# Node units inside the edge loops of a two-layer message-passing kernel

## The edit

A unit of 512 nodes is handled inside the edge loops, once the loop has passed a half (`complete`) after which no receiver of the unit can come. The half is computed from the known distribution of the receivers, and the check that chooses the sorted path (`fits`) also tests it on the real receivers. Eleven units are `early`; the last two (512 and 106 nodes) are `late` and go through `finish0` and behind the second loop. In the first loop the unit's work is spread over seven steps, from 7 to 13 halves behind `complete`, and uses bank 3; the filter is therefore left with bank 2 alone. The second table's rows are kept in `sums[:, 1]` and stored by SyncE when its own loop is over. In the second loop a unit's output product, statistics and normalisation take steps 6 to 9, with ScalarE's table set changed to log and exp and back for each unit. Layer 1's copy of the edge directions moves from ACT to DVE. The directions are normalised, and the output weights made, inside the first loop. All loops over halves are written out. The path for unsorted receivers stays; ACT runs its 13 `unit_soft_log` steps and `all_roots` on either path, and DVE waits for their end ahead of the second loop.

```diff
+def all_halves(iterations, step, behind):
+
+    count = iterations * SLOTS
+    for n in range(count + behind):
+        step(Half(n, count))
...
+def complete_after(edges, nodes, halves):
+
+    whole = nodes // (UNIT_TILES * P)
+    ends = [edges / HALF * math.sqrt((u + 1) * UNIT_TILES * P / nodes) for u in range(whole)]
+    return [min(2 * math.ceil((e + 1.5) / 2), halves) for e in ends] + [halves]
...
+            u = early_at(h.rel - 9)
+            if u is not None:
+                unit_soft_log(dense0, u)
+            u = early_at(h.rel - 11)
+            if u is not None:
+                root(dense0, u)
...
-        for_halves(act, iterations, layer0, 2)
...
+        all_halves(iterations, layer0, 4)
...
+        for u in late:
+            unit_soft_log(dense0, u)
+        for u in late:
+            root(dense0, u)
+
+        for u in units:
+            unit_soft_log(dense0_any, u)
+        all_roots(dense0_any)
+        a.preload_act_table_set("silu_and_others")
...
+            u = early_at(h.rel - 8)
             if u is not None:
+                wait(act, dense1["moments"], u.upto())
+                a.preload_act_table_set("natural_log_exp_and_others")
+                root(dense1, u)
+                a.preload_act_table_set("silu_and_others")
+        all_halves(iterations, layer1, 1)
...
+        for n in range(SLOTS):
+            load_embedding(Half(n, halves))
+        store_units(units, s_rows, v_dram, table_rows, s_table)
+        for n in range(SLOTS, halves):
+            load_embedding(Half(n, halves))
+        store_units(units, s_done, out, out_rows, s_out)
+        sp.wait_ge(s_out, 16 * len(units))
...
-        pool.wait_ge(dense0["first"], last_unit + 1)
-        pool.wait_ge(s_norm, 2)
-        g.memset(sums[:, :, :], 0.0).then_inc(s_zeroed, 1)
-        table_stored(table1)
+        pool.wait_ge(s_table, 16 * len(units))
...
         def filter0(h):
             p = h.parity
-            b = h.before(2)
+            b = h.before(1)
             wait(pe, L0["msg"], b.upto())
             wait(pe, L0["soft"], h.upto())
-            products(filtB[p], HALF_CHUNKS, P, lambda j: hid[:, p, j * P:(j + 1) * P],
+            products(filtB[0], HALF_CHUNKS, P, lambda j: hid[:, p, j * P:(j + 1) * P],
                      Wf2_sb[:], 0).then_inc(L0["filt"], 1)
...
+        def first_unit(sm, u, out_bank):
+
+            wait(pe, L0["added"], complete[u.rel] if sm is dense0 else halves)
+            t_.matmul(out_bank[:, 0:u.cols], Wm1_sb[:], sums[:, 0, unit_cols(u)],
+                      start=True, stop=True).then_inc(sm["first"], 1)
+
+        def add_features(out_quads, u):
+
+            return t_.matmul(out_quads[0:u.rows, 0:u.tiles, :], ident[0:u.rows, 0:u.rows],
+                             x_sb[0:u.rows, u.rel * UNIT_TILES:u.rel * UNIT_TILES + u.tiles, :],
+                             start=False, stop=True, skip_group_check=True)
+
+        def second_unit(sm, u, out_quads):
+
+            wait(pe, sm["hidden"], u.upto())
+            pe.wait_ge(d_x, 16 * (FEATURE_LOADS + bool(nodes % P)))
+            products(out_quads, u.tiles, u.rows,
+                     lambda t: unit_hid[u.slot][:, t * P:t * P + u.rows], Wm2_sb[:], 1)
+            add_features(out_quads, u).then_inc(sm["second"], 1)
...
+            b = h.before(5)
+            if b.real():
+                window_sums(L0, b, 1)
             b = h.before(3)
             if b.real():
                 filter0(b)
-            b = h.before(5)
-            if b.real():
-                window_sums(L0, b, 1)
+            u = early_at(h.rel - 7)
+            if u is not None:
+                wait(pe, s_rows, u.upto(1))
+                first_unit(dense0, u, bank[3])
+            u = early_at(h.rel - 9)
+            if u is not None:
+                second_unit(dense0, u, quads[3])
+            u = early_at(h.rel - 11)
+            if u is not None and u is not early[-1]:
+                turn_new(dense0, u, bank[3])
+            u = early_at(h.rel - 12)
+            if u is not None and u is not early[-1]:
+                up_unit(dense0, u, quads[3])
+
+        def finish0():
+
+            a, b, c = early[-1], late[0], late[1]
+            first_unit(dense0, b, bank[0])
+            first_unit(dense0, c, bank[1])
+            turn_new(dense0, a, bank[3])
+            second_unit(dense0, b, quads[6])
+            second_unit(dense0, c, quads[7])
+            up_unit(dense0, a, quads[3])
+            turn_new(dense0, b, bank[0])
+            turn_new(dense0, c, bank[1])
+            up_unit(dense0, b, quads[6])
+            up_unit(dense0, c, quads[7])
...
+        def output_unit(sm, u, out_quads):
+
+            wait(pe, L1["added"], complete[u.rel] if sm is dense1 else halves)
+            pe.wait_ge(s_weights, 2)
+            for t in range(u.tiles):
+                first = (u.rel * UNIT_TILES + t) * P
+                for k, w in enumerate((W_outA, W_outB)):
+                    t_.matmul(out_quads[0:u.rows, t, :], sums[:, k, first:first + u.rows], w[:],
+                              start=(t == k == 0), stop=False, skip_group_check=True)
+            add_features(out_quads, u).then_inc(sm["second"], 1)
...
+            u = early_at(h.rel - 6)
+            if u is not None:
+                wait(pe, s_done, u.upto(2))
+                output_unit(dense1, u, quads[6 + u.slot])
...
+        then(v.tensor_scalar(lowest[:], pair_no[:], float(complete[0] // 2),
+                             float(UNIT_TILES * P), ALU.is_ge, ALU.mult))
+        for u in early[1:]:
+            then(v.tensor_scalar(is_bessel[:], pair_no[:], float(complete[u.rel] // 2),
+                                 float(UNIT_TILES * P), ALU.is_ge, ALU.mult))
+            then(v.tensor_tensor(lowest[:], lowest[:], is_bessel[:], ALU.add))
+        then(v.scalar_tensor_tensor(out=fits, in0=dst_f[:], scalar=lowest[0:pairs, :], in1=fits,
+                                    op0=ALU.is_ge, op1=ALU.mult))
+        v.tensor_reduce(fits_row[:], fits, AXES.X, ALU.min).then_inc(s_fits, 1)
...
+            v.tensor_copy(ways[p], dirT[:, :, :, :].rearrange("p a b c -> p (a b) c")
+                          [:, at(h.number(HALF_CHUNKS), HALF_CHUNKS), :])\
+                .then_inc(L1["ways"], 1)
...
+        def statistics(sm, u, source):
+
+            rows = slice(0, u.rows)
+            wait(dve, sm["second"], u.upto())
+            for t in range(u.tiles):
+                last = v.bn_stats(stats[rows, u.slot, t, :], source[rows, t, :])
+            last.then_inc(sm["stats"], 1)
+            wait(dve, sm["stats"], u.upto())
+            for t in range(u.tiles):
+                last = v.bn_aggr(mean_var[rows, u.rel, t, :], stats[rows, u.slot, t, :])
+            last.then_inc(sm["moments"], 1)
+
+        def normalise(u, source, scales, signal):
+
+            rows = slice(0, u.rows)
+            for t in range(u.tiles):
+                last = v.tensor_scalar(row_tile(u, t), source(t), mean_var[rows, u.rel, t, 0:1],
+                                       scales[rows, u.rel, t:t + 1], ALU.subtract, ALU.mult)
+            last.then_inc(signal, 1)
...
+        def copy_turned(sm, u, source):
+
+            wait(dve, sm["turned"], u.upto())
+            wait(dve, sm["product"], u.upto(2))
+            v.tensor_copy(unit_T[:, u.slot, 0:u.cols], source[:, 0:u.cols]).then_inc(sm["copied"], 1)
+
+        def copy_rows(sm, u, source):
+
+            wait(dve, sm["product"], u.upto())
+            v.tensor_scalar(table_rows(u), source[0:u.rows, 0:u.tiles, :], 1.0 / math.sqrt(MUL),
+                            None, ALU.mult).then_inc(s_rows, 1)
+
+        def clear_sums(u):
+
+            end = width if u is units[-1] else u.rel * UNIT_TILES * P + u.cols
+            v.memset(sums[:, 0, u.rel * UNIT_TILES * P:end], 0.0)
...
+        def finish0():
+
+            a, b, c = early[-1], late[0], late[1]
+            cap_unit(dense0, b, bank[0])
+            cap_unit(dense0, c, bank[1])
+            normed_unit(a, quads[3])
+            max_unit(dense0, b, bank[0])
+            max_unit(dense0, c, bank[1])
+            for u in units:
+                dve.sem_inc(dense0_any["capped"], 1)
+            copy_turned(dense0, a, bank[3])
+            statistics(dense0, b, quads[6])
+            statistics(dense0, c, quads[7])
+            copy_rows(dense0, a, quads[3])
+            normed_unit(b, quads[6])
+            normed_unit(c, quads[7])
+            copy_turned(dense0, b, bank[0])
+            copy_turned(dense0, c, bank[1])
+            copy_rows(dense0, b, quads[6])
+            copy_rows(dense0, c, quads[7])
+            for u in units:
+                dve.sem_inc(dense0_any["moments"], 1)
+            for u in late:
+                clear_sums(u)
...
+            if h.rel in (12, 14):
+                unit_directions(h.rel // 2 - 6)
+            if h.rel == 24:
+                output_weights()
...
+            u = early_at(h.rel - 8)
+            if u is not None:
```

(194 more changed lines are left out.)

255 lines of the change are left out of this document (75 added, 180 removed).

## The program it belongs to

```python
# layer 0
h = x @ W_lin.T
ef = shifted_softplus(gaussians(edge_weight) @ Wf1 + bf1) @ Wf2 + bf2      # 50 gaussians
agg = segment_sum(h[src] * ef, dst)
x = layernorm(x + shifted_softplus(agg @ Wm1 + bm1) @ Wm2 + bm2)
# layer 1
w = (silu(silu(emb(edge_weight) @ w0 + b0) @ w1 + b1) @ w2 + b2).reshape(-1, 4, 32)
xs, xv = x[:, :32] @ W_up0, einsum(x[:, 32:], W_up1)                       # the second table
m = messages(w, xs[src], xv[src], edge_attr / |edge_attr|)                 # 256 channels
x = layernorm(x + segment_sum(m, dst) @ (W_out0, W_out1) / scale)
```

## Baseline

| what | value |
|---|---|
| device time, median of 3 | 2148.76 us |
| the profiled execution: its own time, its span | 2146.51 us, 2144.6 us |
| busy share of the span: PE, DVE, POOL, ACT | 85%, 64%, 70%, 31% |
| chain that ended last: POOL, PE, issue | 52%, 21%, 19% |
| one gather of 128 rows on POOL: busy, idle before it | 0.94 us, 0.30 us |
| stretch 600 to 990 us (first loop): PE busy, granted clock | 308.57 of 390 us, 0.79 |
| stretch 1700 to 2040 us (second loop): PE busy, granted clock | 320.22 of 340 us, 0.95 |

### One profiled run, no edit

How to read it: one execution, slowest core, us unless ns; L and a number is a source line. 1 busy time by engine, 2 the same in 40 slices (tenths; PEclk the granted TensorE clock), 3 DMA queues, 4 the chain that set the end, 5 groups by cost and what they waited for, 6 DMA issues and landing times.

```text
span 2144.6 us, 34850 instructions
## 1 busy us (share of the span) xinstructions
PE 1828.1 (85%) x10138; PEld 1371.1 (64%) x10138; DVE 1364.5 (64%) x2905; ACT 664.7 (31%) x1195; POOL 1508.9 (70%) x1599
## 2 busy tenths in 40 slices
PE   6877877777788777877779999998999999999987
PEld 5665665666566565665457777676766776667666
DVE  6755555555555555555646767767676676776774
ACT  3644443444344444443551111111111111111115
POOL 4777777777777777777047777777777777777770
PEclk9788778788877878778878989999999899998998
DMA  7522223222222222222022222222222222222222
GB/s 210 139 79 83 78 79 82 78 79 82 78 83 78 78 82 78 80 81 63 9 79 53 56 56 56 56 56 56 56 56 56 56 56 56 55 56 55 56 54 63
DMA packets 105683, 152.31 MB, mean 71 GB/s; under 512 B 33982, under 2 KB 65490, under 8 KB 105546
## 3 DMA queue, kind: packets, MB, share of 16 engines
q0 software_dynamic: 50656, 103.11, 18.6%
q1 hardware_dynamic: 54652, 46.76, 7.2%
q10 hardware_dynamic: 336, 2.01, 0.3%
HBM read 138.53 MB, written 13.21 MB: 71 GB/s over the span
## 4 chain that ended last, share of the span: by engine, by line
POOL 52%; PE 21%; issue 19%; DVE 3%; DMA 2%; ACT 1%; SPq 1%; DVEq 0%; ACTq 0%; POOLq 0%
POOL sent L440 52%; PE bank L843 8%; PE bank L828 4%; PE bank L907 2%; PE bank L899 1%; PE bank L830 1%; PE bank L1012 1%; DMA unit_in<-in_x 1%; PE bank L795 1%; ACT h L722 1%; PE bank L981 1%; DVE msg L1180 1%; PE bank L787 1%; DMA sent<-up_table,senders 1%; DVE dot L1175 1%
## 5 line engine op out<-in xcount | busy, mean ns | idle before, releaser
L440 POOL DMA_INDIRECT sent<-up_table,senders x784 | 739.8, 944 | 267.0 <-issue 234.7
L440 POOL DMA_INDIRECT sent<-h_table,senders x784 | 741.5, 946 | 264.5 <-issue 238.3
L843 PE MATMUL bank<-onehot,msg 128*128 128x128 f32 x4704 | 735.6, 315 | 13.2 <-DVE sums L1126 7.3
L843 PEld LDWEIGHTS bank<-onehot,msg 128*128 128x128 f32 x4704 | 652.4, 219 | 116.3 <-issue 97.6
L828 PE MATMUL bank<-Wf_sb,hid 128*128 128x128 f32 x1568 | 286.6, 340 | 85.0 <-DVE hid L1142 84.7
L1152 DVE TENSOR_TENSOR msg<-bank,sent 128x512 f32<-128x512 f32 x196 | 135.4, 691 | 342.3 <-issue 172.8
L828 PEld LDWEIGHTS bank<-Wf_sb,hid 128*128 128x128 f32 x1568 | 246.9, 240 | 142.4 <-DVE hid L1142 92.9
L643 ACT ACTIVATE soft<-soft 128x512 f32<-128x512 f32 (+1 forms) x209 | 131.2, 628 | 567.0 <-DVE soft L1133 530.6
L828 PEld LDWEIGHTS bank<-w_sb,h 64*128 64x128 f32 x1568 | 192.2, 190 | 155.8 <-issue 130.9
L710 ACT ACTIVATE bank<-dirT 128x12 f32 (+1 forms) x196 | 35.9, 183 | 806.5 <-DVE msg L1184 806.5
L1113 DVE TENSOR_TENSOR onehot<-relT,bank 128x512 f32<-128x512 f32 x392 | 266.0, 679 | 24.1 <-PE bank L843 19.6
(11 more groups left out here) (135 smaller groups left out, 1345.0 us busy)
## 6 DMA issues: line engine op xcount, KB each, us to landing
basis<-in_edge_weight SPq DMA_DIRECT2D x196, 100.0 KB
sent<-h_table,senders POOLq DMA_INDIRECT x784
sent<-up_table,senders POOLq DMA_INDIRECT x784, 2.5
basis<-near_lengths SPq DMA_DIRECT2D x196, 16.0 KB
radial_embedding<-basis SPq DMA_DIRECT2D x196, 16.0 KB
emb_in<-radial_embedding SPq DMA_DIRECT2D x98, 32.0 KB
unit_in<-in_x SPq DMA_DIRECT2D x12, 256.0 KB, 3.4
h_table<-h SPq DMA_DIRECT2D x12, 256.0 KB, 2.9
```

Of the source, the lines that this page charges most:

```text
L440: pool.indirect_dma_start(sent[:, n % SLOTS, j, :], None, table, bass.IndirectOffsetOnAxis(pick, 0))\
L843: last = t_.matmul(ps[:, k, :], msg[:, p, j, k * P:(k + 1) * P], onehot[:, p, j, :], start=(j == 0), stop=(j == HALF_CHUNKS - 1))
```

## Expected

Both edge loops were taken as bound by POOL's gathers, one per 1.25 us; gains lie where POOL is silent. Minus 57 and minus 32, plus 4 and plus 5, sum to minus 80: about 2069 us, range 2056 to 2094.

## Timing with the edit

The edit saved 3.9% of the run time.

The changed kernel takes 2065.83 us, the median of four executions (2057.45 to 2068.68), against 2148.9 us before: a ratio of 0.9611 with a 95% interval of 0.9591 to 0.963, 83 us less. The profiled execution took 2057.45 us (span 2055.7 us) and is the fastest of the four.

What follows compares the result with a forecast made beforehand.

Steps and rivals of the forecast that it cites:

- The table could be ready at 1052 us instead of 1108.8: Between the loops: only two late units remain behind the last addition, some 21 us, so gathers start earlier, minus 57 us.
- The end 32 us earlier: After the second loop: two units' output work takes some 8 us, last store 4.5; 2113 instead of 2144.6, minus 32.
- The units' work fits into the loops: Second loop: eleven units add about 2.7 us each on PE plus waits, mostly absorbed by the four slots; plus 5 us.
- The rival, that PE would bind the second loop: Second loop: at clock 0.79 a half takes about 5.65 us instead of 5.0, giving 2195 us; chance of slower 0.04.
- Four us given back for a stall: Second loop's start: 13 empty pairs, 17 us, delay first messages to about 23 us where 20 are allowed; POOL stalls about 4.
- Five us for PE's extra work: Second loop: eleven units' PE work and waits for ACT's table changes cost plus 5 us, most of it backlog at the end.

## Afterwards

### Why the prediction was right, and which of its steps were not

The forecast was 2069 us with a range of 2056 to 2094; 2065.83 us were measured. The main cause is the one it named: both edge loops run at the pace at which POOL issues gathers, 1.25 us each, and the change cuts the two stretches in which POOL issues none. From the last gather of the first loop to the first of the second they fell from 85.3 to 28.4 us, and from the last gather to the end from 55.1 to 20.3 us. That is 91.8 us in the traces; 2.9 us were given back elsewhere. Each part was also taken back alone. With the node network, normalisation and table of all 13 units behind the first loop the silence was 86.1 us again and the kernel took 2116.39 us, 50.6 us more; with the output units behind the second loop the end was 53.8 us and the kernel took 2092.77 us, 27 us more. Together that is 78 of the 83 us.

- *The table could be ready at 1052 us instead of 1108.8, minus 57 us.* The first gather came at 1054.05 us, and the silence became 57.0 us shorter. Right. The chain of the last two units, from the last addition to the gather, took 21.9 us where 21 were reckoned.
- *The end 32 us earlier.* It became 34.8 us shorter: 10.5 us lie between the last addition and the end, where 12.5 were reckoned, and the addition itself followed the last gather sooner (9.8 us after its issue instead of 11.0). In a second execution of the same kernel, with the clock at half speed there, the end was 31.4 us shorter.
- *The units' work fits into the loops.* Right as far as the traces tell. The first loop's gathers took 980.5 us with the work inside and 980.6 without. The second loop's took 979.5 us with its units' work inside, in the kernel whose first units stand behind the first loop, against 980.7 before the change.
- *The rival, that PE would bind the second loop, at 2195 us.* It did not come. PE's busy time rose from 476 to 491 us of 500, and POOL issued as many gathers. The share of 95% before the change was no sign of a limit: with only the loops written out and no work added to PE, it was 99%, at 2144.63 us. The Trainium skill ("Perfetto Trace Analysis", Identifying the Most-Contended Engine) calls the busy share of matmuls "not a good measure of how close you are to roofline". These traces agree: at 99% POOL's pace was kept, with 401 gathers in the 500 us.
- *Four us given back for a stall, because ScalarE's 13 empty exp and log pairs between the loops, which only the path for unsorted receivers needs, make the first messages come 23 us after the first gather, where 20 are allowed.* A stall of 4.2 us came, but the kernel before had one of 3.4 us at the start of its second loop, which the sum overlooked: in this execution the net cost was under 1 us, and the gather stretch grew by 0.7. The mechanism was half wrong too. The first messages ended 19.4 us after the first gather, in time. POOL stalled 34 us in, for the messages of the third half, while PE worked at clock 0.50, half speed. In a second execution of the same kernel the first messages ended 21.2 us after the first gather and POOL waited 1.8 us for them, as reckoned, but longer for later ones, 4.5 and 3.6 us. Two things go together here, the first silu's time and the time at which the clock comes back (the table behind this list). With the silu early and the clock late, a stall of 2.3 or 3.4 us is left, so the late silu is not needed for it. How much the late silu adds is not shown, as no run moves one of the two alone.
- *Five us for PE's extra work, mostly as backlog at the end.* This term was wrong in its reason. In the first trace the second gather stretch was 0.7 us longer than before, and no backlog stood at the end. What does cost some us, and differently in each execution, goes with the clock: a second trace of the same kernel had a gather stretch of 986.6 instead of 981.4 us and an end of 23.7 instead of 20.3 us, with a clock of 0.68 instead of 0.89 from 1080 to 1100 us and of 0.67 instead of 0.93 from 10 to 20 us behind the last gather. The same 16 products of the last window took 3.79 us there instead of 2.05.

| times in us, counted from the second loop's first gather | first silu | clock back at full | POOL's stalls above 0.5 us |
|---|---|---|---|
| before the change | 3.4 | 34 | 3.4 |
| changed, first loop's units put back behind it | 2.0 | 33 | 2.3 |
| changed, the execution read first | 7.1 | 30 | 4.2 |
| changed, a second execution | 9.0 | 40 | 1.8, 4.5, 3.6 |
| changed, without the empty pairs (2060.46 us) | 0.9 | 23 | none |

The nearness of 2069 to the median owes something to luck. The sum gave back 9 us of 89. The first trace, of the fastest execution, gave back 2.9 of 91.8, and the median lies 8.4 us above that execution. The two traces put such a difference into the clock at two places, of which the sum knew nothing.

The writing out of the loops is not the cause: alone it gives a ratio of 0.9985, at most 5.6 us by its interval, and leaves the silence at 85.8 us. Open is what sets the length of the time at half clock. With 12 extra products that kept PE busy between the loops, the clock fell to 0.50 all the same from 1067 to 1084 us, the median was 2062.85 us, and the executions lay from 2062 to 2072 us.

### What to carry to other kernels

Where one engine issues at a fixed pace through the loops, look for the stretches in which it issues nothing: work moved out of them into the loops was gained nearly whole here, as the other engines kept within the buffers' reach. Ask what is left between the loops on *every* engine, work that only an unused path needs included, because a shorter pause may no longer hide it (here the first silu came 7.1 instead of 3.4 us after the first gather). The Trainium skill names the same move ("Perfetto Trace Analysis", Optimization Strategy): interleave stretches of a kernel that have different limits. Here it gave 83 us of 2149. Before a stall is charged to a change, look whether the kernel before has it already.

### What the runs showed of the hardware

- In the changed kernel PE stood still for 7.4 us, waiting for the first silu, up to 1061.85 us. Its granted clock was 0.50 (1.2 GHz) then and stayed there until 1084 us, although PE was busy for 10.00 of 10 us from 1070 to 1080. In a second execution it came back at 1092.6 us. The same was seen before the change: PE stood still for 4.8 us ahead of the second loop, and the clock was 0.50 until 1143 us.
- The changed kernel's eight executions lie within 13.6 us (2057.45 to 2071.0), four with the first loop's units behind it within 1.8 us, and thirteen of the kernel before within 7.4 us. What makes the difference in spread is not shown.
- A change of ScalarE's table set took 1.28 us each time, 22 times in the second loop, and POOL never waited more than 0.3 us for messages after its one stall at the start of the loop. The load's own time is the one that the Trainium skill states ("ScalarE: Activation LUTs", What ACT_TABLE_LOAD costs), about 1283 ns.
